# Attention and gated memory on eight cores: fp32 projections of shifted inputs, with later products spread between the row maxima

## The chip, the cores and the metric

The kernel runs on all 8 cores of one Trainium2 chip. Each core has a TensorE (PE), VectorE (DVE), ScalarE (ACT), GpSimd (POOL) and a SyncE (SP) that here only issues DMAs. The cores don't talk to each other. The metric is the device time of the slowest core in microseconds.

## What is computed

Sixteen batches of 256 x 256 go through two residual layers. The first is attention with one extra key per query, its own:

```python
query = seq2 + b_self
key = jnp.concatenate([seq1 + b_prev, seq2 + b_self], 1)
value = jnp.concatenate([seq1, seq2], 1)
q = (query @ Wq + bq).reshape(b, l2, H, DH).transpose(0, 2, 1, 3)
k = (key @ Wk + bk).reshape(b, l1 + l2, H, DH).transpose(0, 2, 1, 3)
v = (value @ Wv + bv).reshape(b, l1 + l2, H, DH).transpose(0, 2, 1, 3)
score_prev = jnp.einsum('bhqd,bhkd->bhqk', q, k[:, :, :l1]) * SCALE
score_self = (q * k[:, :, l1:]).sum(-1, keepdims=True) * SCALE
score_prev = jnp.where(mask[:, None, None, :], score_prev, -jnp.inf)
weights = jax.nn.softmax(jnp.concatenate([score_prev, score_self], -1), axis=-1)
attn = jnp.einsum('bhqk,bhkd->bhqd', weights[..., :-1], v[:, :, :l1])
attn = attn + weights[..., -1:] * v[:, :, l1:]
x = x + attn @ Wo + bo
```

The second layer (gates, a moving average per channel, a memory over time, a layer norm) is the same before and after the change.

## The kernel before, in words

Each core takes two batches, b = 0 and 1. Everything is transposed: channels lie on the 128 partitions in two blocks (NB = 2), positions on the free axis. Every engine runs its own list of instructions in the order in which it is written, and semaphores join the lists.

**Projections.** Five products per batch: q and k from the shifted inputs, `ks` (the key of the query's own row), `vs` and `vp` (values of the own row and of the other sequence). Each is 2 x 2 blocks of 128 x 128 by 256. `split_product` (L383) makes every block from three matmuls in the type fp32r, on a top part and a rest of weights and inputs. The parts come from `cut` (L898, VectorE: mask the lower bits), `cut_copy` (L703, ScalarE) and `rest` (L903, VectorE, for two weights GpSimd L1282). The shifts b_self and b_prev are not added to the inputs; `bias_product` (L376) multiplies them with the weights, and the result goes into the bias.

**Stacks.** For the scores, q and k are split into three bf16 parts (high, middle, low; L708, L714, L912, L917), and DMAs lay six pairs of parts on the partitions of `q_stack` and `k_stack` (L302), so that one bf16 matmul over 96 rows is an fp32-like score for a head. A mask row and constant rows are added by DMAs on the SP queue (`other_rows`, L328), which waits for GpSimd to make them.

**Row maxima, then scores.** `max_scores` (L446) writes a head's 256 x 256 scores to one of two `m_bank`s, and VectorE's `maximum` (L941) takes the row maxima (688 ns each). After eight heads `top_parts` (L950 to L965) splits the maxima into three bf16 parts, `top_rows` (L455) transposes them, ScalarE copies (L739), and SP sends them into three more rows of `q_stack` (`stack_max`, L338). Then `scores` (L466) gives scores less the maximum in one of two `s_bank`s, ScalarE takes the exponential (L753), and `values` (L479) multiplies four heads with the values. TensorE's list has all sixteen maxima of batch 0, with bf16 filler matmuls (`keep_warm`, L411) between them, then the maxima of batch 1 alternating with the scores of batch 0, then the scores of batch 1 with single steps of batch 0's output between them. After that comes the second layer, from 78.5 us.

## Time and profile before

| | |
|---|---|
| median of 3 runs | 125.66 us (125.26 to 125.66) |
| the profiled execution | 125.37 us |
| its slowest core's span | 123.6 us (the others 121.6 to 122.7) |
| PE busy | 106.6 us, 86% |
| DVE busy | 82.8 us, 67% |
| ACT busy | 52.6 us, 43% |
| POOL busy | 40.1 us, 32% |
| mean granted TensorE clock of that core | 0.967 |

All rows are of the slowest core. A time of a row counts from the start of the span, and the profiled execution is 1.8 us longer than the span. Matmuls overlap, so a single one's duration is more than its pace; the chain shows the pace. An fp32 matmul has two instructions in the trace.

### The profile page before, as it was taken

To read this page: it belongs to the slowest core of one execution; us is meant where nothing else is said; L and a number is where in the kernel's file an instruction comes from. 1 tells how busy PE (TensorE), PEld (TensorE's weight loads), DVE (VectorE), ACT (ScalarE), POOL (GpSimd) and SP (SyncE) were. 2 spreads that over 40 slices of the span, in tenths; PEclk is the share of its full clock that TensorE was granted. 3 is DMA by queue.
4 is the path that set the end of the run, shared out by engine and by line. 5 is a ranking of instruction groups with operands and counts; after the bars stand their busy time and mean duration, and the time that the engine had idled before them with its cause. 6 is when DMAs were issued, how large, how long until landed. Compare 5 with 4: busy or idle time off the path is not lost.

```text
span 123.6 us, 1987 instructions; the slowest of 8 cores (121.6 to 123.6 us)
## 1 busy us (share of the span) xinstructions
PE 106.6 (86%) x701; PEld 76.9 (62%) x701; DVE 82.8 (67%) x186; ACT 52.6 (43%) x106; POOL 40.1 (32%) x57
## 2 busy tenths in 40 slices
PE   5899999996867979996899898797999999899830
PEld 1469999983622435452675465576779988798410
DVE  2389937519799897986685992156997266709671
ACT  4144686692651047784767541637311212020200
POOL 6427406000341003000039920008364828541120
PEclk9999999999995599999999999999999999999997
DMA  3894037877785000000000000000000000000202
GB/s 59 192 325 103 15 92 227 257 213 211 185 290 191 4 5 0 7 0 4 5 4 0 0 5 0 0 0 0 0 0 5 3 3 0 0 0 0 85 0 85
DMA packets 6905, 7.95 MB, mean 64 GB/s; under 512 B 1486, under 2 KB 4880, under 8 KB 6896
## 3 DMA queue, kind: packets, MB, share of 16 engines
q1 hardware_dynamic: 6688, 7.44, 21.1%
q0 software_dynamic: 208, 0.40, 1.2%
q8 instruction: 5, 0.08, 0.3%
q14 instruction: 4, 0.03, 0.1%
HBM read 4.03 MB, written 0.52 MB: 37 GB/s over the span
## 4 chain that ended last, share of the span: by engine, by line
PE 59%; DVE 15%; issue 10%; POOL 5%; DMA 3%; ACT 3%; POOLq 1%; DVEq 0%; SPq 0%; ACTq 0%
PE x_bank L390 8%; PE o_bank L479 7%; PE o_bank L372 6%; DVE row_max L941 6%; PE x_bank L372 6%; PE m_bank L446 5%; PE s_bank L466 5%; POOL qk_room L1325 4%; DMA soma_room<-in_wq 3%; PE m_bank L523 3%; PE m_bank L390 2%; PE s_bank L390 2%; PE o_bank L411 2%; DVE qf L1001 2%; PE m_bank L372 2%
## 5 line engine op out<-in xcount | busy, mean ns | idle before, releaser
L753 ACT ACTIVATE probs<-s_bank 128x512 f32<-128x512 f32 x32 | 18.4, 597 | 16.7 <-PE s_bank L466 16.4
L941 DVE TENSOR_REDUCE row_max<-m_bank 128x2 f32<-128x512 f32 x32 | 21.2, 688 | 6.2 <-PE m_bank L446 6.1
L446 PE MATMUL m_bank<-k_stack,q_stack 97*128 97x256 bf16 x64 | 14.1, 307 | 4.1 <-DVE row_max L941 3.5
L446 PEld LDWEIGHTS m_bank<-k_stack,q_stack 97*128 97x128 bf16 x64 | 4.7, 103 | 12.9 <-DVE row_max L941 10.6
L466 PE MATMUL s_bank<-q_stack,k_stack 100*128 100x256 bf16 x64 | 11.7, 274 | 0.9 <-ACT probs L753 0.7
L479 PE MATMUL o_bank<-probs,v_ones 128*32 128x256 f32 x128 | 8.6, 385 | 1.6 <-ACT probs L753 1.6
L1316 POOL TENSOR_TENSOR state_in<-far_in,mod_n 128x512 f32<-128x512 f32 (+1 forms) x4 | 4.6, 1168 | 12.0 <-DVE mod_n L1015 12.0
L466 PEld LDWEIGHTS s_bank<-q_stack,k_stack 100*128 100x128 bf16 x64 | 5.4, 99 | 4.6 <-ACT probs L753 2.9
L1325 POOL TENSOR_TENSOR qk_room<-qk_room 128x448 f32<-128x448 f32 (+2 forms) x6 | 5.9, 978 | 7.1 <-DVE qk_room L1044 7.0
L411 PE MATMUL o_bank<-warm 128*128 128x512 bf16 x18 | 6.9, 545 | 1.4 <-DVE warm L1104 1.4
L1325 POOL TENSOR_TENSOR qk_room<-qk_room,v_self 128x384 f32<-128x384 f32 (+3 forms) x8 | 5.9, 743 | 2.6 <-DVE v_self L1044 1.4
L479 PEld LDWEIGHTS o_bank<-probs,v_ones 128*32 128x32 f32 x128 | 3.3, 109 | 4.8 <-ACT probs L753 2.8
L411 PE MATMUL s_bank<-warm 128*128 128x512 bf16 x13 | 6.3, 485 | 0.0
L1334 POOL TENSOR_SCALAR soma_room<-blend,pow_col 128x256 f32<-128x256 f32 x2 | 1.1, 554 | 15.7 <-DVE blend L1176 15.7
L1306 POOL TENSOR_TENSOR self_pv<-v_self,self_p 128x512 f32<-128x512 f32 x2 | 2.5, 1242 | 9.4 <-issue 9.4
L1295 POOL TENSOR_TENSOR far_in<-consts,sp 128x768 f32<-128x768 f32 x1 | 1.5, 1491 | 12.0 <-DVE sp L1148 12.0
L411 PEld LDWEIGHTS o_bank<-warm 128*128 128x128 bf16 x18 | 2.2, 134 | 4.3 <-issue 2.2
L1001 DVE TENSOR_TENSOR_SCAN qf<-sp_u,x1t 128x256 f32<-128x256 f32 x4 | 4.7, 1210 | 0.0
L1329 POOL TENSOR_TENSOR rstd<-var_eps,minus_half 128x2 f32<-128x2 f32 x2 | 1.4, 706 | 8.7 <-DVE var_eps L1086 8.7
L1026 DVE SCALAR_TENSOR_TENSOR kf<-qf,x1t 128x512 f32<-128x512 f32 x2 | 1.6, 824 | 3.8 <-ACT qf L800 3.8
L703 ACT ACTIVATE x_top<-x_bits 128x512 fp32r<-128x512 f32 x4 | 2.5, 630 | 3.3 <-DVE x_bits L898 3.3
L975 DVE TENSOR_TENSOR den<-s_bank,self_p 128x16 f32<-128x16 f32 x2 | 0.3, 170 | 4.9 <-PE s_bank L488 4.9
(297 smaller groups left out, 282.0 us busy)
## 6 DMA issues: line engine op xcount, KB each, us to landing
q_stack<-qk_room SPq DMA_DIRECT2D x12, 128.0 KB, 2.9
k_stack<-qk_room SPq DMA_DIRECT2D x9, 128.0 KB, 2.4
x2t<-in_x2t SPq DMA_DIRECT2D x2, 256.0 KB, 5.5
xt<-in_xt SPq DMA_DIRECT2D x2, 256.0 KB, 6.1
wg<-in_wg SPq DMA_DIRECT2D x1, 512.0 KB
out<-result SPq DMA_DIRECT2D x2, 256.0 KB, 2.0
k_stack<-qk_room POOLq DMA_DIRECT2D x3, 128.0 KB, 3.3
soma_room<-in_wq SPq DMA_DIRECT2D x1, 256.0 KB, 3.9
```

What stands on the lines that cost most here:

```text
L372: ins = mm(dst, lhs(k), rhs(k), start=(k == (kbs[0] if first is None else first)), stop=(k == (kbs[-1] if last_of is None else last_of)))
L390: last = mm(dst[:, E * n:E * n + E], x[:, k, blk(n)], y[:, k, :], start=(k == 0 and i == 0), stop=(k == NB - 1 and i == 2))
L411: mm(dst[:, :], warm[:, 0:P], warm[:, :], start=True, stop=True)
L446: last = mm(dst[:, T * t:T * t + T], q_stack[b][rows, slot(h), blk(t)], k_stack[b][rows, slot(h), :], start=True, stop=True)
L466: last = mm(dst[:, T * k:T * k + T], k_stack[b][rows, slot(h), blk(k)], q_stack[b][rows, slot(h), :], start=True, stop=True)
L479: last = mm(dst[32 * j:32 * j + 32, T * (g % 2):T * (g % 2) + T], v_ones[b][:, k, h, :], probs[:, h % 8, k, :], start=(k == 0), stop=(k == ...
L523: last = mm(dst[:, T * e:T * e + T], wg[:, k, blk(e)], x1t[b][:, k, :] if k < NB else ctx_t[:, k - NB, :], start=(k == 0), stop=(k == 2 * ...
L753: fn(probs[:, h % 8, :, :], halves(bank_of[f"a{h}", b]), ACT.Exp).then_inc(probs_ready.sem, 1)
L941: v.reduce_max(row_max[b][:, :, h], halves(bank_of[f"m{h}", b]), AX.X).then_inc(max_ready.sem, 1)
L1001: last = v.tensor_tensor_scan(ctx_t[:, c, :], sp_u[:, 0:1].to_broadcast([P, T]), x1t[b][:, c, :], 0.0, ALU.mult, ALU.add)
L1316: last = g.tensor_tensor(state_in[:, lo:hi, :], far_in[:, lo:hi, :], mod_n[:, k, :].unsqueeze(1).to_broadcast([P, hi - lo, D]), ALU.mult)
L1325: g.tensor_tensor(rows, rows, near_p[n % len(near_p)][:, :, 0:CH - n], ALU.add).then_inc(near_added.sem, 1)
```

## The change

- The input shifts are added to the inputs on VectorE (`shifted`), and the five products of a batch are plain fp32 matmuls: four of 256 columns each, instead of twelve in fp32r. All cuts, rests and bias products are gone.
- The high part of q and k is taken by ScalarE straight from PSUM, in halves; the middle part's rest is a `scalar_tensor_tensor` on VectorE from PSUM. The scale is applied in the exponential. GpSimd makes the two low parts of batch 1.
- Six products stand ahead of the first maximum (q, k, ks, vp of batch 0, q and k of batch 1). The other four are cut into 16 quarters, one after each of the maxima 0 to 11 and 13 to 16, in place of the fillers. At the start 14 fillers stand instead of 7 and 5.
- All 32 maxima and 32 scores are one loop in which the scores follow `LAG` = 14 heads behind. The scores 6 to 17 go round three banks. `values` is split into two halves.
- The constant rows go by ScalarE's queue (batch 0) and GpSimd's (batch 1), the mask rows by GpSimd's, the rows of the maxima by ScalarE's. Five of the later weights are loaded between the stacks of the batches, four after the first rows of maxima have landed.
- The small functions of the time constants stand at the start, the softmax of `blend` before the maxima.

```diff
+LAG = 14
+THREE = range(6, 18)
+WARM = 14
...
+        uses = [("q0", 0, x_bank[0], (q_ready, 0, 1)), ("q1", 0, x_bank[1], (q_ready, 0, 1)),
+                ("k0", 0, s_bank[0], (k_res_made, 0, 1)), ("k1", 0, s_bank[1], (k_res_made, 0, 2)),
+                ("ks", 0, o_bank[0], (self_prod_ready, 0, 1)), ("vp", 0, o_bank[1], (v_ready, 0, 1)),
+                ("q", 1, s_bank[0], (q_ready, 1, 1)), ("self", 0, x_bank[1], (self_score_ready, 0, 1)),
+                ("k", 1, s_bank[1], (k_res_made, 1, 2)), ("ks", 1, o_bank[0], (self_prod_ready, 1, 1)),
+                ("vs", 0, x_bank[0], (v_self_ready, 0, 1)), ("self", 1, o_bank[1], (self_score_ready, 1, 1)),
+                ("vs", 1, x_bank[1], (v_self_ready, 1, 1)), ("top0", 0, x_bank[0], (top_t_ready, 0, 1)),
+                ("vp", 1, x_bank[1], (v_ready, 1, 1))]
...
+        three = s_bank + [x_bank[1]]
+        uses += [(f"a{s % H}", s // H, three[s % 3] if s in THREE else s_bank[s % 2], (probs_ready, s // H, s % H + 1))
...
-            sp_eng.wait_ge(set_pool, POOL_ROWS)
-            other_rows(0)
-            other_rows(1)
-            stack_parts(sp_eng, 0, q_part, q_stack, (q_high, q_mid, q_low), q_stacked, 0)
-            stack_parts(sp_eng, 0, k_part, k_stack, (k_high, k_mid, k_low), k_stacked, 1, (1, 2))
+            stack_parts(sp_eng, 0, q_part, q_stack, (q_high, q_mid, q_low), q_stacked, 0, (0, 1))
+            stack_parts(sp_eng, 0, k_part, k_stack, (k_high, k_mid, k_low), k_stacked, 1, (1,))
+            stack_parts(sp_eng, 0, q_part, q_stack, (q_high, q_mid, q_low), q_stacked, 0, (2,))
+            stack_parts(sp_eng, 0, k_part, k_stack, (k_high, k_mid, k_low), k_stacked, 1, (2,))
+            for name, dst in loads_rest[:5]:
+                load(dst, name, loaded_rest)
             stack_parts(sp_eng, 1, q_part, q_stack, (q_high, q_mid, q_low), q_stacked, 0)
             stack_parts(sp_eng, 1, k_part, k_stack, (k_high, k_mid, k_low), k_stacked, 1)
-            for name, dst in loads_rest:
+            sp_eng.wait_ge(max_stacked[0][0], 16)
+            for name, dst in loads_rest[5:]:
                 load(dst, name, loaded_rest)
...
+            def by_block(name, done, b, weights, rows, es):
+
+                for e in es:
+                    if b == 0:
+                        bank(f"{name}{e}", b)
+                    elif e == 0:
+                        bank(name, b)
+                    product(block_of(name, b, e), lambda k: weights[:, k, blk(e)], lambda k: rows[:, k, :], range(NB))\
+                        .then_inc(done.sem, 1)
...
+            after_max = {**quarters(0, ks_of, 1), **quarters(4, vs_of, 0), **quarters(8, vs_of, 1),
+                         **quarters(13, vp_of, 1)}
+            after_score = {5: [lambda: top_rows(0, 1)], 12: [lambda: top_rows(1, 0)],
+                           20: [lambda: top_rows(1, 1)], 21: [blend_rows], 22: [lambda: sums_natural(0)],
+                           23: [output_bias], 25: [lambda: attended(0)], 27: [lambda: attention_out(0)],
+                           29: [lambda: hidden(0)], 30: [lambda: input_gate(0)]}
+            for n in range(B * H + LAG):
+                if n >= LAG:
+                    s = n - LAG
+                    scores(s // H, s % H)
+                if n < B * H:
+                    max_scores(n // H, n % H)
+                    if n in after_max:
+                        product_of, b, ns, ks = after_max[n]
+                        product_of(b, ns, ks)
+                    if n == 9:
+                        top_rows(0, 0)
+                    if n == 12:
+                        self_of(1)
+                if n >= LAG:
+                    if s >= 5 and s % 4 in (1, 2):
+                        values((s // 4 - 1) // 4, (s // 4 - 1) % 4, s % 4 - 1)
+                    for stage in after_score.get(s, ()):
+                        stage()
...
+            def whole_q(b):
+                wait(act, q_res_made, b, NB)
                 for e in range(NB):
...
+                wait(act, top_t_ready, b, e + 1)
+                dst = q_stack[b][TOP_ROW:TOP_ROW + NPARTS, :, :].rearrange("r (h e) t -> r h e t", e=NB)[:, :, e, :]
+                act.dma_start(dst, top_t[b][:, e, :]).then_inc(max_stacked[e][b], 16)
...
+            def shifted(dst, whole, name, loaded, ready, b):
+
+                dve.wait_ge(loaded[b], 16)
+                for k in range(NB):
+                    last = v.tensor_scalar(dst[b][:, k, :], whole[b][:, k, :], col(name, k), None, ALU.add)
+                last.then_inc(ready[b], 1)
+
+            def middle(b, name, bias, part, res, high, res_made, mid):
+
                 if b:
                     wait(dve, mid, b - 1, 1)
-                v.tensor_tensor(res[ALL], whole[b][ALL], part[b][0], ALU.subtract).then_inc(res_made.sem, 1)
+                for e in range(NB):
+                    wait(dve, high, b, e + 1 if b == 0 else NB)
+                    v.scalar_tensor_tensor(res[:, e, :], block_of(name, b, e), bias[:, e:e + 1], part[b][0][:, e, :],
+                                           ALU.add, ALU.subtract).then_inc(res_made.sem, 1)
...
+            for n in range(B * H):
+                maximum(n // H, n % H)
+                if n == 1:
+                    middle_k(1)
+                if n == 5:
                     self_products(1)
...
+            constant_rows(pool, 1)
...
+            masked_rows(pool, 0)
+            masked_rows(pool, 1)
             stack_parts(pool, 0, k_part, k_stack, (k_high, k_mid, k_low), [k_high_stacked], 1, (0,))
...
+            lower(q_part, q_res, q_mid, q_low)
             step(g.tensor_tensor(far_in[:, :, :], c_far_e, sp[:, 0:D].unsqueeze(1).to_broadcast([P, 6 * CH, D]),
                                  ALU.mult))
             assert done[0] == POOL_FAR
 
+            lower(k_part, k_res, k_mid, k_low)
```

TensorE's list up to the first maxima, before. The names in it: `cols` are the shifts, `soma_room`, `mixed` and `gate_room` hold Wq, Wk and Wv:

```order
L411 MATMUL o_bank1<-warm 128x512 x7
L372 MATMUL o_bank0<-cols,soma_room 128x1 x4
L411 MATMUL o_bank1<-warm 128x512 x5
L390 MATMUL x_bank0<-x2_rest0,wq_top 128x256
L390 MATMUL x_bank0<-x2_top0,wq_rest 128x256
L390 MATMUL x_bank0<-x2_top0,wq_top 128x256
...
L372 MATMUL o_bank1<-cols,mixed 128x2 x4
...
L446 MATMUL m_bank0<-k_stack0,q_stack0 128x256 x2
L411 MATMUL s_bank1<-warm 128x512
L446 MATMUL m_bank1<-k_stack0,q_stack0 128x256 x2
```

And after:

```order
L398 MATMUL o_bank1<-warm 128x512 x14
L368 MATMUL x_bank0<-queries0,soma_room 128x256 x2
L368 MATMUL x_bank1<-queries0,soma_room 128x256 x2
L368 MATMUL s_bank0<-keys0,mixed 128x256 x2
L368 MATMUL s_bank1<-keys0,mixed 128x256 x2
L368 MATMUL o_bank0<-queries0,mixed 128x256 x4
L368 MATMUL o_bank1<-gate_room,xt0 128x256 x4
L368 MATMUL s_bank0<-queries1,soma_room 128x256 x4
L368 MATMUL s_bank1<-keys1,mixed 128x256 x4
L434 MATMUL x_bank1<-head_of,self_prod 128x8 x4
L450 MATMUL m_bank0<-k_stack0,q_stack0 128x256 x2
L368 MATMUL o_bank0<-queries1,mixed 128x256
```

The bias product between the fillers is gone, q and k of batch 0 get a bank per block, and a quarter follows each maximum.

ScalarE's list from the first input part to the self scores, before (`qk_room` holds the bf16 parts, `self_pv` and `attn` the rests):

```order
L708 ACTIVATE qf0<-x_bank0,bias_q 128x256 x2
L714 ACTIVATE qk_room0<-qf0 128x512
L714 ACTIVATE qk_room0<-self_pv 128x512
L703 ACTIVATE wv_top<-temporal 128x512
L708 ACTIVATE kf0<-x_bank1,bias_kp 128x256 x2
L714 ACTIVATE qk_room0<-kf0 128x512
L714 ACTIVATE qk_room0<-attn 128x512
L708 ACTIVATE qf1<-m_bank0,bias_q 128x256 x2
L714 ACTIVATE qk_room1<-qf1 128x512
L714 ACTIVATE qk_room1<-self_pv 128x512
L708 ACTIVATE kf1<-m_bank1,bias_kp 128x256 x2
```

And after, from the constant rows on:

```order
L299 DMA q_stack0<-one_row 1x16x256
L299 DMA k_stack0<-minus_rows 3x16x256
L703 ACTIVATE qk_room0<-x_bank0,cols 128x256
L703 ACTIVATE qk_room0<-x_bank1,cols 128x256
L697 ACTIVATE qk_room0<-self_pv 128x512
L703 ACTIVATE qk_room0<-s_bank0,cols 128x256
L703 ACTIVATE qk_room0<-s_bank1,cols 128x256
L697 ACTIVATE qk_room0<-attn 128x512
...
L713 ACTIVATE v_ones0<-o_bank1 128x32x16
L703 ACTIVATE qk_room1<-s_bank0,cols 128x256 x2
L718 ACTIVATE self_score0<-x_bank1 128x32
L697 ACTIVATE qk_room1<-self_pv 128x512
```

The copies of the high parts read PSUM (`x_bank`, `s_bank`) instead of `qf` and `kf`, and the self scores of batch 0, which wait for TensorE, now stand in the middle of the work on batch 1's q.

The SP queue after its first loads, before:

```order
L326 DMA q_stack<-one_row 1x16x256
L326 DMA k_stack<-minus_rows 3x16x256
L326 DMA k_stack<-mask_rows 1x16x256
...
L302 DMA q_stack<-qk_room 16x8x512 x6
L302 DMA k_stack<-qk_room 16x8x512 x3
L302 DMA q_stack<-qk_room 16x8x512 x6
L302 DMA k_stack<-qk_room 16x8x512 x6
L307 DMA wo<-in_wo 128x512
...
L307 DMA wg<-in_wg 128x1024
L338 DMA q_stack<-top_t 3x8x256 x4
```

And after:

```order
L316 DMA q_stack<-qk_room 16x8x512 x5
L316 DMA k_stack<-qk_room 16x8x512 x2
L316 DMA q_stack<-qk_room 16x8x512
L316 DMA k_stack<-qk_room 16x8x512
L321 DMA wo<-in_wo 128x512
...
L321 DMA wg<-in_wg 128x1024
L316 DMA q_stack<-qk_room 16x8x512 x6
L316 DMA k_stack<-qk_room 16x8x512 x6
L321 DMA wsoma<-in_wsoma 128x512
...
L321 DMA gamma_beta<-in_gamma_beta 128x512
```

The six constant and mask rows are gone from it, and the loads of the later weights stand between the two batches and behind a wait.

## Rows read from the trace of the kernel before

**Rows 1.** windows of the slowest core: engine busy us (instructions), clock, DMA

```profile
27.00:44.00 17.00, 13.54 (x73) 6.88 (x71) 14.95 (x30) 5.30 (x12) 2.99 (x2) 0.80 0.59 171
44.00:56.40 12.40, 11.41 (x110) 5.83 (x109) 10.25 (x27) 8.81 (x18) 1.06 (x1) 1.00 0.01 2
56.40:78.50 22.10, 19.36 (x169) 12.03 (x166) 15.02 (x38) 11.75 (x24) 8.23 (x13) 1.00 0.01 3
78.50:123.60 45.10, 37.34 (x210) 30.71 (x210) 27.25 (x64) 11.41 (x25) 17.72 (x20) 0.98 0.03 12
```

**Rows 2.** chain that ended last: start us, duration us, engine, tile, line

```profile
9.21 2.56 PE x_bank L390 x12
...
21.87 1.40 PE o_bank L390 x12
...
23.27 0.79 PE o_bank L430 x8
...
71.61 1.00 PE o_bank L479 x16
...
80.18 1.73 PE x_bank L372 x8
```

**Rows 3.** timeline of PE: start us, duration us, line, operation

```profile
1.45 3.17 PE L411 MATMUL o_bank<-warm 128*128 128x512 bf16 x7 [1.45 <-DVE warm L1104]
...
16.41 0.28 PE L390 MATMUL m_bank<-x_rest,wq_top 128*128 128x256 f32 x1
...
26.83 0.39 PE L446 MATMUL m_bank<-k_stack,q_stack 97*128 97x256 bf16 x2
...
43.84 0.38 PE L466 MATMUL s_bank<-q_stack,k_stack 100*128 100x256 bf16 x2
...
50.56 0.39 PE L466 MATMUL s_bank<-q_stack,k_stack 100*128 100x256 bf16 x2
```

**Rows 4.** timeline of DVE, same columns

```profile
6.68 0.43 DVE L898 TENSOR_SCALAR x_bits<-x2t 128x512 int32<-128x512 int32 x1 [0.35 <-DMA x2t<-in_x2t]
...
8.45 1.49 DVE L898 TENSOR_SCALAR x_bits<-xt 128x512 int32<-128x512 int32 x1 [0.22 <-DMA xt<-in_xt]
...
13.91 1.16 DVE L1136 TENSOR_SCALAR sp_u<-sp_u 128x18 f32<-128x18 f32 x1
...
29.07 0.87 DVE L935 SCALAR_TENSOR_TENSOR self_prod<-x_bank,bias_ks,qf 128x256 f32<-128x256 f32 x2
...
34.45 2.49 DVE L941 TENSOR_REDUCE row_max<-m_bank 128x2 f32<-128x512 f32 x4
...
56.45 0.69 DVE L941 TENSOR_REDUCE row_max<-m_bank 128x2 f32<-128x512 f32 x1 [0.97 <-PE m_bank L446]
```

**Rows 5.** timeline of ACT, same columns

```profile
2.75 0.22 ACT L812 ACTIVATE sp_u<-sp_t 128x18 f32<-128x18 f32 x1 [0.74 <-DVE sp_t L1106]
...
13.12 0.82 ACT L708 ACTIVATE qf<-x_bank,bias_q 128x256 f32<-128x256 f32 x2
...
13.97 0.63 ACT L714 ACTIVATE qk_room<-qf 128x512 bf16<-128x512 f32 x1
...
26.50 1.28 ACT L834 ACT_TABLE_LOAD   x1
...
47.93 0.36 ACT L739 ACTIVATE top_t<-x_bank 24x256 bf16<-24x256 bf16 x1
```

**Rows 6.** timeline of POOL, same columns

```profile
13.76 1.28 POOL L1282 TENSOR_TENSOR wv_rest<-gate_room,temporal 128x512 fp32r<-128x512 f32 x1 [2.03 <-DVE temporal L898]
...
18.67 1.71 POOL L302 DMA_DIRECT2D k_stack<-qk_room  x3 [3.63 <-ACT qk_room L714]
```

**Rows 7.** timeline of the SP queue, same columns

```profile
11.76 0.63 SPq L326 DMA_DIRECT2D q_stack<-one_row  x1
...
16.02 3.80 SPq L302 DMA_DIRECT2D q_stack<-qk_room  x6
```

**Rows 8.** DMA issues of the page: KB each, median us to landing

```profile
q_stack<-qk_room SPq DMA_DIRECT2D x12, 128.0 KB, 2.9
```

More of the change, by code:

```diff
@@ L95, in part_of @@
             return two[:, n % 2, :].rearrange("p (k t) -> p k t", k=NB)
-        wq_parts, wk_parts, wv_parts = ([sb(f"w{n}_{part}", [P, NB, E], F32R) for part in ("top", "rest")]
-                                        for n in "qkv")
         wo, wsoma, wtemp, wout = (sb(n, [P, NB, E]) for n in ("wo", "wsoma", "wtemp", "wout"))
@@ L140, in build @@
         xt, x2t = each("xt", [P, NB, T]), each("x2t", [P, NB, T])
-        x_parts, x2_parts = ([[sb(f"{n}_{part}{b}", [P, NB, T], F32R) for part in ("top", "rest")] for b in range(B)]
-                             for n in ("x", "x2"))
+        keys, queries = each("keys", [P, NB, T]), each("queries", [P, NB, T])
         x_bits, x2_bits = sb("x_bits", [P, NB, T]), sb("x2_bits", [P, NB, T])
@@ L283, in halves, with block_of @@
             return bank[:, :].rearrange("p (n t) -> p n t", n=NB)
+        def block_of(name, b, n):
+            return halves(bank_of[name, b])[:, n, :] if b else bank_of[f"{name}{n}", b][:, 0:T]
         def over_blocks(row):
@@ L646, in output_bias @@
                 last.then_inc(set_pe, 1)
-            values(0, 3)
-            between = {1: [lambda: top_rows(1, 1)], 2: [lambda: sums_natural(0)], 3: [blend_rows], 4: [output_bias],
-                       7: [lambda: attended(0)], 9: [lambda: attention_out(0)],
-                       12: [lambda: hidden(0)], 14: [lambda: input_gate(0)]}
-            for h in range(H):
-                scores(1, h)
-                if h >= 5 and h % 4 == 1:
-                    values(1, h // 4 - 1)
-                for stage in between.get(h, ()):
-                    stage()
@@ L658, in _, with quarters @@
-            values(1, 3)
+            pe.wait_ge(set_dve, 1)
+            for _ in range(WARM):
+                keep_warm(o_bank[1])
+            pe.wait_ge(loaded_wq, 16)
+            q_of(0)
+            pe.wait_ge(loaded_wk, 16)
+            k_of(0)
+            ks_of(0)
+            pe.wait_ge(loaded_wv, 16)
+            vp_of(0)
+            q_of(1)
+            k_of(1)
+            pe.wait_ge(loaded_ident, 48)
+            self_of(0)
+            def quarters(first, product_of, b):
+                return {first + NB * n + k: (product_of, b, (n,), (k,)) for n in range(NB) for k in range(NB)}
@@ L660, in _ @@
+            for k in range(NB):
+                values(1, 3, k)
             sums_natural(1)
@@ L1293, in _, with lower @@
             pool.wait_ge(loaded_consts, 32)
-            pool.wait_ge(set_dve, DVE_BIAS + 2)
+            pool.wait_ge(set_dve, DVE_SOFT)
+            def lower(part, res, mid, low):
+                wait(pool, mid, 1, 1)
+                g.tensor_tensor(part[1][2], res[:, :, :], part[1][1], ALU.subtract).then_inc(low.sem, 1)
+            lower(q_part, q_res, q_mid, q_low)
             step(g.tensor_tensor(far_in[:, :, :], c_far_e, sp[:, 0:D].unsqueeze(1).to_broadcast([P, 6 * CH, D]),
```

423 lines of the change are left out of this document (150 added, 273 removed).

## The prediction

> **What bounds the kernel now.** I read the windows by stage first, then the chain that ended last, then the timeline of each engine where the chain changes hands. From 27.0 to 44.0 us TensorE is busy 13.54 us of 17.0 at a mean granted clock of 0.80, while VectorE is busy 14.95 [rows 1]. From 44.0 to 56.4 both are nearly full, and from 56.4 to 78.5 TensorE carries 19.36 of 22.1 us. The last 45.1 us are not touched by the edit. So what can be won lies before 78.5 us: in the time to the first row maximum (its scores start at 26.83), in the 17.0 us from there to the first score with the maximum folded in (43.84) [rows 3], and in the 12.6 us from there to the last maximum (56.45) [rows 4].
>
> Two facts set the first part. TensorE runs the first product at its low level, 1.2 GHz: 12 matmuls of 256 columns take 2.56 us at 9.21, a pitch of 0.213, and 1.40 us, a pitch of 0.117, at 21.87 [rows 2]; the pace changes only around 16.4 [rows 3]. And the split parts wait for VectorE and ScalarE, which both work on every input.
>
> **Part 1, to the first maximum.** A product now costs four fp32 matmuls instead of twelve split ones: 1.73 us against 1.40 at full clock, both in the trace [rows 2], so each is 0.33 us dearer and ten are 3.3 us dearer. But only q0, k0, ks0, vp0, q1 and k1 stand before the first maximum, where nine stood; vs0, ks1 and vs1 move behind it, with vp1, in quarters. The two bias products go as well. The cuts and rests on the inputs go; instead VectorE adds a column per half. Take x2t0 landed at 6.68 as now [rows 4]; a 512-wide pass took 0.43, so two 256-wide ones about 0.5: queries ready at 7.2. Fourteen fillers at the pace of seven in 3.0 us end at 7.4 [rows 3], if the clock is low, sooner if not. xt0 landed at 8.45 [rows 4], keys ready at 9.0. Then TensorE, at full clock, goes 7.4, 9.1 (q0), 10.9 (k0), 12.6 (ks0), 14.3 (vp0), 16.1 (q1), 17.8 (k1), and with 0.79 for the self scores [rows 2] 18.6.
>
> That is the end only if the parts are stacked by then. ScalarE's high part of q0 (0.41 per half [rows 5]) ends at 9.5, q's middle copy (0.63 [rows 5]) at 10.7, k's high at 11.4, k's middle at 12.6; VectorE's two lower parts end at 13.3. SP issues at 0.63 us each (six in 3.80 [rows 7]): three from 9.5, two from 11.4, two of k from 12.7, one of q's low from 13.9 and the ninth and last, k's low, from 14.6. With 2.9 from issue to landing [rows 8] that is 17.5. Margin 1.1 us. The constant rows, 4.3 us of SP's queue at present (11.76 to 16.02 [rows 7]), would have stood in front of this; on ScalarE's queue they take an estimated 1.5 us from about 6.0, before q0's first half is there at 8.3. ScalarE's three table loads stay 1.28 us each [rows 5], but two now stand ahead of these rows: the first function ends at 2.97 [rows 5], and 2.97 + 1.28 + 0.2 + 1.28 + 0.2 = 5.9. The cover is 0.8 us. First maximum: 18.6 against 26.83, a gain of 8.2.
>
> POOL's three issues for k's high part took 1.71 us while VectorE subtracted [rows 6]: 0.57 each, as SP's. [...]
>
> **Part 2, to the first score.** Fourteen maxima precede it instead of eighteen. Four maxima take 2.49 us in a row, a pitch of 0.61 [rows 4]: 8.5. VectorE also has the middle of k1 (0.9), the self products of batch 1 (0.87 [rows 4]) and the top parts (1.0). A new wait stands on ScalarE: `self_scores(0)` is between the high part of q1 and its middle copy, so the middle of q1, the whole q1 and the high part of k1 queue behind TensorE's self scores: 18.7 + 0.2 + 0.55 + 0.82 + 0.82 = 21.0, and VectorE, done with two maxima at 20.2, waits 0.8 for it. Sum 12.1, so about 31.1. TensorE's own work, 14 pairs at 0.22 (two passes of 256 columns at little less than the 0.117 above), 13 quarters at 0.43, 1.0 for the rest, is 9.7 and lies beside. The maxima's row needs the top rows: ready at 28.0, copied at 28.6, and the DMA took at most 2.3 us (copy over at 48.29 [rows 5], used at 50.56 [rows 3]): 30.9, just hidden. First score 31.1 against 43.84.
>
> **Part 3, 18 maxima with 18 scores.** TensorE: 36 pairs at 0.23, three quarters, seven halves of values at 0.5 (sixteen passes are 1.00 [rows 2]), two transposes: 13.5. VectorE: 18 maxima at 0.61, two sets of top parts: 12.6. ScalarE about 13, with 0.6 to 0.8 for each DMA issue that it takes over from SP. Before, TensorE filled 92% of such a stage [rows 1]: 14.7. One new stall: `top_rows(0, 1)` stands after score 5, score 8 needs it, and copy plus DMA are 2.7 us, while TensorE has 1.4 us of work between; the third bank does not help there. I price it at 0.6, half of 1.3, since ScalarE catches up meanwhile; 0 and 1.3 are its ends. Last maximum 46.4.
>
> **Part 4, the scores left.** 22.1 us now [rows 1]. Two scores and half a group of values fewer are 1.0; of 2.7 idle I take off 0.8, as the halves come sooner: 20.3, ends 19.3 and 21.1. 66.7, against 78.5 before. The 45.1 after it stay: a span of 111.8. The profiled execution lasted 125.37 with a span of 123.6, so add 1.8; the median of the runs is 0.3 above it. **Forecast 113.9 us.**
>
> **Rivals.** (a) The gain stops at the first maximum. Two banks for maxima keep TensorE and VectorE in lockstep, sixteen quarters put 6.9 us on TensorE where one product of 1.40 stood, ScalarE has more in order; then the rest lasts as before: 125.66 - 8.2 = 117.5. For it: 92% of 44.0 to 56.4 is full already. Against it: TensorE was idle 3.5 of the 17.0 us from 27.0 and spent more on fillers, so the quarters find room, and its clock of 0.80 there.
> (b) The clock comes late on one core, as here at 16.4: half pace from 7.4 to 16.4 loses 4.5 us, 118.4. Against it: fourteen fillers without the gap of the bias product ahead of q0.
> (c) Slower than before. The clock stays at its low level, 1.2 GHz, until the first score: the 10.4 + 0.8 + 9.7 us of TensorE before it double, 2.4 of that hidden under VectorE: +18.5, 132.4. It decides for slower once over 11.8 us are lost, so only if the low level lasts through most of both parts. Against it: fp32 products ran at full pace at 80.18 [rows 2].
> (d) VectorE blocked by GpSimd. An 18-wide operation took 1.16 us at 13.91 [rows 4], ending with GpSimd's subtraction of 1.28 from 13.76 [rows 6], and a 512-wide pass that takes 0.43 at 6.68 took 1.49 at 8.45. Batch 1's two lower parts and the far factors now run on GpSimd until about 25.7, half a microsecond ahead of the first top parts; late, they hold the top rows 1.5 us: 115.4. [...]
> (e) More is gained: no stall at the ninth score (-0.6), part 4 at its low end (-1.0), and fillers that lift every core's clock early, so that the slowest span is 1.0 nearer to the other cores': 111.3.
> (f) The change isn't what it says: parts wait for SP all the same, for example at 1 us per issue. Then nine issues from 9.5 end at 18.5, the last lands at 20.4, 1.8 later than TensorE is ready: 115.7.
>
> **Numbers.** Forecast 0.55; (a) 0.16, (b) 0.07, (c) 0.03, (d) 0.06, (e) 0.10, (f) 0.03. 110.5 to 118.5 holds about 8 in 10 with the tails of each. A measurement tells 0.5% here. Slower takes (c) and a little of what I cannot name: 0.04; within 0.5% 0.02; faster 0.94.
>
> **What would show it.** In the trace after: L368 pairs at 1.73 per product from about 7.4 (else b or c); first L450 at 18.6 (later with SP idle: f); one stall of about 0.8 at VectorE's `attn` from k_high; first L470 at 31.1; a gap ahead of the ninth score; last row maximum at 46.4; from there 65 us to the end. The forecast fails if the first maximum is later than 21, or if the stage from it to the last is longer than 29.

## The result, and the profile after

The changed kernel took **131.15 us** (median of three runs, 130.76 to 131.91) against 125.66: slower, ratio 1.046 with a 95% interval of 1.038 to 1.054. I had forecast 113.9. Its profiled execution lasted 130.76, with a span of 128.9.

The first view to open is the list of cores with their mean granted clock (changed kernel):

```profile
core 0: 125.8 us, clock 0.827
core 1: 128.1 us, clock 0.820
core 2: 125.8 us, clock 0.829
core 3: 128.4 us, clock 0.820
core 4: 128.8 us, clock 0.812
core 5: 128.9 us, clock 0.812
core 6: 126.4 us, clock 0.826
core 7: 127.5 us, clock 0.820
```

Before, the eight stood at 0.965 to 0.989. The windows of the slowest core, 5, show where it changes (columns as in rows 1: PE, PEld, DVE, ACT, POOL busy us and instructions, granted clock, DMA share, GB/s):

```profile
8.00:10.00 2.00, 2.00 (x11) 1.77 (x10) 1.00 (x4) 0.95 (x2) 1.71 (x2) 1.00 1.01 304
10.00:12.00 2.00, 2.00 (x10) 1.73 (x10) 0.94 (x3) 1.36 (x3) 0.69 (x2) 0.99 1.05 167
12.00:14.00 2.00, 2.00 (x9) 1.71 (x8) 1.90 (x5) 1.36 (x3) 1.87 (x5) 0.81 1.14 151
14.00:16.00 2.00, 2.00 (x10) 1.68 (x9) 1.70 (x7) 0.44 (x3) 0.21 (x1) 0.81 1.10 272
```

From about 12 us the clock is 0.81 of full, and it does not come back above that to the last instruction; stretches of the low level lie inside (0.57 and 0.52 from 22 to 26 us). 0.81 is neither of the two levels of the kernel before (1.2 and 2.4 GHz). The timeline of PE shows what that does to equal products (start us, duration, line, operation):

```profile
1.45 5.11 PE L398 MATMUL o_bank<-warm 128*128 128x512 bf16 x14 [1.45 <-DVE warm L1095]
7.38 1.96 PE L368 MATMUL x_bank<-queries,soma_room 128*128 128x256 f32 x8 [0.82 <-DVE queries L888]
9.18 1.89 PE L368 MATMUL s_bank<-keys,mixed 128*128 128x256 f32 x8
10.91 2.06 PE L368 MATMUL o_bank<-queries,mixed 128*128 128x256 f32 x8
...
14.89 2.28 PE L368 MATMUL s_bank<-queries,soma_room 128*128 128x256 f32 x8
16.99 2.27 PE L368 MATMUL s_bank<-keys,mixed 128*128 128x256 f32 x8
...
21.08 0.42 PE L450 MATMUL m_bank<-k_stack,q_stack 97*128 97x256 bf16 x2 [0.87 <-DMA q_stack<-qk_room]
```

From start to start, the product at 9.18 (k of batch 0) takes 1.73 us and the one at 14.89 (q of batch 1) 2.10: 1.73 / 2.10 is 0.82. By stage (the rows start at the first maximum, the first score, the last maximum and the end of the values of batch 1), core 5:

```profile
21.10:34.90 13.80, 13.38 (x65) 9.24 (x66) 11.26 (x24) 4.45 (x10) 5.84 (x6) 0.74 0.58 145
34.90:53.10 18.20, 16.87 (x135) 9.03 (x137) 13.66 (x30) 11.57 (x23) 1.06 (x1) 0.81 0.21 60
53.10:76.10 23.00, 22.08 (x160) 12.59 (x160) 11.73 (x29) 9.94 (x20) 8.05 (x13) 0.81 0.01 1
76.10:128.90 52.80, 45.58 (x210) 37.04 (x210) 27.34 (x64) 11.48 (x25) 17.35 (x20) 0.79 0.03 11
```

Against [rows 1] this says two things. The values of batch 1 are done at 76.1, where the same stage ended at 78.5 before: even so, the new order is 2.4 us ahead there. Then the end stage, untouched by the edit and with the same 210 matmul instructions, lasts 52.8 us instead of 45.1. The net loss appears in work that was not edited.

**The same kernel without the low clock.** I ran the changed kernel again in later groups (all runs below), and some executions kept their clock. This one (e5) took 117.72 us with a span of 115.9. Its slowest core, 3, by the same stages:

```profile
21.70:34.50 12.80, 11.71 (x64) 8.36 (x65) 10.94 (x24) 3.13 (x6) 4.30 (x5) 0.87 0.60 141
34.50:51.30 16.80, 14.76 (x135) 8.09 (x137) 13.59 (x31) 11.28 (x23) 1.06 (x1) 1.00 0.22 65
51.30:71.00 19.70, 18.69 (x160) 10.97 (x153) 12.38 (x29) 10.04 (x20) 8.06 (x13) 1.00 0.01 1
71.00:115.90 44.90, 37.16 (x210) 30.71 (x210) 27.36 (x64) 11.47 (x25) 17.53 (x20) 0.99 0.03 13
```

This splits the miss. The low clock costs 13.0 us of span (128.9 - 115.9): 1.0, 1.4, 3.3 and 7.9 in the four stages, less 0.6, as the first maximum came 0.6 earlier on the core at the low clock. The other 4.1 us (115.9 against my 111.8) are errors in my pricing of the new order; they come up below.

### The profile page after: what moved, and what is told of

It is laid out like the page before. It is cut to its first block, busy times and chain, and to the rows that moved or that the text cites. A ratio compares the mean times of both kernels' runs of the same rounds, so it can differ in the third digit from the quotient of the medians.

```text
span 128.9 us, 1829 instructions; the slowest of 8 cores (125.8 to 128.9 us)
## 1 busy us (share of the span) xinstructions
PE 115.9 (90%) x634; PEld 80.9 (63%) x634; DVE 74.7 (58%) x178; ACT 48.4 (38%) x99; POOL 41.7 (32%) x63
## 4 chain that ended last, share of the span: by engine, by line
PE 66%; DMA 10%; DVE 7%; issue 7%; SPq 4%; ACT 3%; POOLq 1%; POOL 1%; DVEq 0%
PE x_bank L368 11%; PE o_bank L483 8%; PE o_bank L368 7%; PE m_bank L450 6%; PE s_bank L470 5%; DMA q_stack<-qk_room 5%; PE m_bank L368 4%; DMA x2t<-in_x2t 4%; PE m_bank L528 3%; PE o_bank L528 3%; SPq L316 3%; DVE row_max L929 3%; PE s_bank L368 3%; DMA q_stack<-top_t 2%; PE s_bank L570 2%
## 5 line engine op out<-in xcount | busy, mean ns | idle before, releaser
L740 ACT ACTIVATE probs<-s_bank 128x512 f32<-128x512 f32 x28 | 16.2, 597 | 14.2 <-PE s_bank L470 13.4
L483 PE MATMUL o_bank<-probs,v_ones 128*32 128x256 f32 x128 | 11.6, 444 | 0.7 <-ACT probs L740 0.7
L450 PEld LDWEIGHTS m_bank<-k_stack,q_stack 97*128 97x128 bf16 x64 | 6.7, 112 | 6.0 <-DVE row_max L929 1.8
L1297 POOL TENSOR_SCALAR soma_room<-blend,pow_col 128x256 f32<-128x256 f32 x2 | 0.9, 476 | 18.6 <-DVE blend L1137 18.6
L483 PEld LDWEIGHTS o_bank<-probs,v_ones 128*32 128x32 f32 x128 | 2.8, 114 | 4.8 <-issue 2.8
L368 PE MATMUL o_bank<-queries,mixed 128*128 128x256 f32 x16 | 5.7, 479 | 0.0
L368 PE MATMUL x_bank<-gate_room,x2t 128*128 128x256 f32 x16 | 5.7, 440 | 0.0
L368 PE MATMUL s_bank<-keys,mixed 128*128 128x256 f32 x16 | 4.2, 408 | 0.0
L368 PEld LDWEIGHTS o_bank<-queries,mixed 128*128 128x128 f32 x16 | 3.4, 238 | 0.4
```

The source lines that it names most:

```text
L368: ins = mm(dst, lhs(k), rhs(k), start=(k == (kbs[0] if first is None else first)), stop=(k == (kbs[-1] if last_of is None else last_of)))
L450: last = mm(dst[:, T * t:T * t + T], q_stack[b][rows, slot(h), blk(t)], k_stack[b][rows, slot(h), :], start=True, stop=True)
L483: last = mm(dst[32 * j:32 * j + 32, T * (g % 2):T * (g % 2) + T], v_ones[b][:, k, h, :], probs[:, h % 8, k, :], start=(k == 0), stop=(k == ...
L740: fn(probs[:, h % 8, :, :], halves(bank_of[f"a{h}", b]), ACT.Exp, scale=SCALE).then_inc(probs_ready.sem, 1)
```

## The experiments

Ratios are to the kernel before, run beside. For kernels that kept the clock in some executions they compare those; e17 and e18 fell every time, and theirs are of fallen executions. Where few kept it, the time given is the median of all. A "fall" is an execution in which at least one core's mean clock is under 0.85. The cores were never alone in it: every time it was 0 with 1, 2 with 3, 4 with 5 or 6 with 7, both or neither. The first two groups of runs came from one chip, the third, fourth and fifth each from another; which chip made the first measurement is not on record.

| kernel | fills | falls / executions | pairs fallen | us at full clock | us with a fall |
|---|---|---|---|---|---|
| before (beside all of these) | 7+5 | 0 / 54 | 0 | 124.7 to 127.2 | |
| changed, first measurement | 14 | 3 / 3 | 12 of 12 | | 130.8 to 131.9 |
| changed (e5, e13, e18) | 14 | 3/4, 3/5, 6/6 | 3, 6, 23 | 117.7 to 118.5 | 128.9 to 131.4 |
| changed, 10 fillers (e8) | 10 | 1 / 5 | 1 | 117.0 to 118.7 | 129.3 |
| changed, 7 fillers (e1, e14) | 7 | 0/4, 0/4 | 0 | 117.0 to 117.9 | |
| 7 fillers and one more edit (e10, e11, e12) | 7 | 8/8, 11/11, 5/6 | 13, 16, 8 | 118.3 | 129.6 to 132.7 |
| zero weights (e2) | 14 | 0 / 4 | 0 | 117.7 to 118.5 | |
| zero fillers (e6) | 14 | 4 / 5 | 6 | 118.8 | 129.2 to 131.7 |
| fp32r passes (e3) | 14 | 4 / 6 | 4 | 118.3, 118.5 | 129.6 to 131.1 |
| before, fp32 products (e4, e15) | 7+5 | 0/10, 0/4 | 0 | 125.9 to 128.5 | |
| before, 14 fillers (e7) | 14+5 | 0 / 10 | 0 | 125.0 to 126.1 | |
| before, both (e9) | 14+5 | 5 / 6 | 6 | 125.8 | 138.7 to 139.0 |
| cut weights (e16) | 14 | 0 / 4 | 0 | 119.8 to 121.5 | |
| same pause, whole weights (e17) | 14 | 7 / 7 | 25 | | 132.6 to 134.9 |

### First group: who brings the clock down

My first theory was the fp32 products by themselves; its rivals were the fillers, density whatever the numbers, and new waits instead of the clock.

**e1, seven fillers.**

```
-WARM = 14
+WARM = 7
```

> The changed kernel with 7 fillers at its start instead of 14; nothing else is touched. In the changed kernel the granted clock is 0.81 on all eight cores from about 12 us to the end, and 52.1 us pass from the sums of batch 1 (76.8) to the end, where the kernel before needs 44.5. Theory 1 (the fp32 products on all cores bring the clock down): still 0.81 from 11 to 14 us on, 129 to 133 us. Rival 1 (the 14 fillers in a row do it): the clock stays at 0.95 or more after 12 us, and the time is 116 to 120. Rival 3 (the clock is beside the point, waits and late transfers are the loss): 0.81 or not, within 1% of the changed kernel.

117.48 us, ratio 0.936 (0.931 to 0.941), all cores at 0.98 to 1.00. Theory 1 misses here, and so does the rival that the clock is beside the point. One thing besides the number of fillers changed: the first product takes 2.6 to 3.8 us on all eight cores, against 1.9 to 2.0 with fourteen fillers, so it runs at the low pace in part or in whole. Core 0:

```profile
6.93 3.46 PE L368 MATMUL x_bank<-queries,soma_room 128*128 128x256 f32 x8 [2.32 <-DVE queries L888]
10.22 1.89 PE L368 MATMUL s_bank<-keys,mixed 128*128 128x256 f32 x8
```

**e2, zero weights.**

```
-product(..., lambda k: weights[:, k, blk(e)], ...)
+product(..., lambda k: zeros[:, :], ...)
```

> The changed kernel, all ten projections with a block of zeros as their stationary operand: the same matmuls, order and waits, but what they compute is left out (q, k and v are the biases alone). Theory 1, if what the fp32 products draw is the cause: the clock stays at 0.95 or more past 12 us, and the time is 115 to 119 (the order alone, without the low clock). Rival 2 (how densely matmuls stand, whatever they multiply): 0.81 from about 12 us, 130 to 132. Rival 3 (transfers that land late, new waits): 129 to 132 at any clock.

118.3 us, ratio 0.941 (0.934 to 0.947), 0.976 to 0.991: the same fourteen fillers and the same matmuls in the same order, and no fall. (q, k and v are the biases alone here.) Had it fallen as often as e3 next to it, four of six, four executions without a fall would have a chance of about 1%. So what the products carry matters, not their count alone.

**e3, fp32r passes.**

```
-mm(dst, lhs(k), rhs(k), ...)
+for i in range(4):
+    mm(dst, w_round[:, k, 0:P], x_round[:, k, :], ...)
```

> The changed kernel, each fp32 matmul of the ten projections replaced by four fp32r matmuls of 256 columns, all with the same two operands (the first input and the first weight, rounded once on VectorE, which costs it about 0.9 us more at the start): as many columns pass TensorE in about the same time, but in the format of the kernel before; q, k and v are not computed. Theory 1 in the form that fp32 itself is the cause: the clock stays at 0.95 or more, 116 to 120 us. Rival 2 (density of passes over real numbers, in either format): 0.81 from 11 to 14 us, 129 to 133.

Four falls in six, 129.6 to 131.1, the other two at 118.3 and 118.5. (q, k and v are not computed.) Neither expectation in full: fp32r, the format of the parts in the kernel before, does not protect, but single pairs fell where in the first measurement all four had. Its list of cores is the clearest view of the pairing:

```profile
core 1: 114.9 us, clock 0.987
core 2: 127.6 us, clock 0.826
core 3: 127.3 us, clock 0.828
core 4: 114.1 us, clock 0.996
```

**e4, the kernel before with fp32 products.** `x` and `y` are the raw tiles, one matmul for three:

```
-for i, (x, y) in enumerate(((lt, rr), (lr, rt), (lt, rt))):
-    last = mm(..., x[:, k, blk(n)], y[:, k, :], start=(k == 0 and i == 0), ...)
+last = mm(..., x[:, k, blk(n)], y[:, k, :], start=(k == 0), ...)
```

> The kernel before, its ten projections as plain fp32 matmuls (4 instead of 12 each) of the raw weights and inputs; order, fillers, cuts and rests as they are. Theory 1: the clock falls to 0.81 between 11 and 20 us on all cores and stays; 3.3 us for ten products that are 0.33 dearer, part of it hidden, plus 7.6 in the end stage and some 3 to 6 ahead of it: 135 to 143. Rival 4 (it takes the new order, with fillers, products and quarters without gaps): the clock stays near 0.97 as before, 126 to 130.

126.35 us, ratio 1.006 (1.004 to 1.009), no fall in ten. Theory 1, that fp32 products are enough, does not hold on this chip. The dearer products cost 0.8 us where I had summed 3.3; why so little, no run here shows.

### Second group: the start

**e5, the changed kernel again.** No edit.

> The changed kernel as it is, beside the others on the same chip. With 7 fillers it took 117.5 us at a clock of 0.98 to 1.00; this one took 131.15 at 0.81 to 0.83. Theory 2 (its own start brings the clock down: 14 fillers and then fp32 products with no pause, all at full pace): 129 to 132 us, 0.81 from 11 to 14 us on at least one pair of cores in every run. Rival (it was the chip or the moment, the number of fillers has no part): 116 to 120 at 0.98 or more.

129.6 us, and three falls in four: cores 2 and 3 in one, 6 and 7 in another, 4 and 5 in the third. The execution at 117.72 had none. So the fall is a matter of chance for each pair and each execution, and one pair is enough, as the slowest core is the time.

**e6, zero fillers.**

```
-step(v.memset(warm[:, :], 1.0))
+step(v.memset(warm[:, :], 0.0))
```

> The changed kernel with the operand of its 14 fillers (and of the six at the end) zero instead of one; times and order of all matmuls are the same. If what the fillers themselves draw counts together with the products: the clock stays at 0.98, 117 to 119 us. If the fillers count only in that products then start at full pace on all cores at 7.4 us: 0.81 from about 12 us, 129 to 132.

Four falls in five, so fillers of zeros do not protect. That the fillers leave TensorE at full pace for the first product may still count.

**e7, the kernel before with fourteen fillers.**

```
-WARM, WARM_LATER = 7, 5
+WARM, WARM_LATER = 14, 5
```

> The kernel before with 14 fillers at its start instead of 7 (the bias product and the 5 later ones stand behind as now); its products are split, in the old order. Theory 2 in its wide form (fillers without a gap and then any dense products): 0.81 from 11 to 20 us, 131 to 138. In its narrow form (it takes the fp32 products as well, as four fp32r passes in their place brought only one pair of cores down, in most runs): 125 to 127 at 0.95 to 0.98. No gain is expected, as the first product waits for its inputs.

125.4 us, ratio 0.999 (0.996 to 1.002), no fall in ten: split products in the old order, at full pace on all eight cores from 8 to 9.5 us on, leave the clock alone on this chip.

**e8, ten fillers.** `WARM = 10`.

> The changed kernel with 10 fillers. Their end, 4.5 us at 7 and 6.6 at 14, would be at about 5.4, and a gap of 1.5 to 2 us stays ahead of the first product. If the full pace of the first products is what counts and ten fillers already bring it: 0.81, 129 to 132. If it is the length of work without a gap: 116 to 118.5, and the first maximum 0.5 to 1.5 earlier than with 7 where inputs are not the limit.

117.86 us, ratio 0.938 (0.930 to 0.946) without the one fall in five. The gap ahead of the first product is 1.1 to 2.2 us, about as expected, but one fall in five is not clear of either neighbour.

### Third group: both together, and three parts of the order

**e9, the kernel before with fp32 products and fourteen fillers.** The edits of e4 and e7.

> The kernel before with both fp32 products in place of the split ones and 14 fillers at its start: neither did anything to the clock alone (126.35 and 125.4 us, 0.95 to 0.98). Theory 3 (a pair of cores falls to 0.81 where both run real fp32 products at full pace within the first 12 us): if the products start at full pace here, some executions have a pair at 0.81 and last 136 to 140; the others 126. If the new order is needed as well (the bias products and the wait for the rests leave gaps of TensorE): 125.5 to 127 in all executions.

Five falls in six, 138.7 to 139.0, and 125.8 in the one without. The old order does it too. Its windows, core 4 (fallen):

```profile
12.00:14.00 2.00, 2.00 (x11) 1.77 (x10) 1.90 (x7) 1.59 (x4) 0.44 (x1) 1.00 0.03 6
14.00:16.00 2.00, 2.00 (x11) 1.74 (x10) 1.55 (x2) 0.78 (x2) 0.82 (x1) 0.95 0.12 19
16.00:18.00 2.00, 2.00 (x9) 1.72 (x8) 0.69 (x1) 1.97 (x5) 0.00 (x0) 0.81 0.37 85
```

Core 0 runs eleven matmuls in each of these windows, at 1.00 throughout. e4, e7 and e9 are a square of two switches (fp32 products, fourteen fillers), and only the corner with both fell. That both are needed is not shown by it: e9 ran on another chip than e4 and e7, and on that chip nearly everything with fp32 products fell:

**e10, later loads behind.**

```
-for name, dst in loads_rest[:5]:      (ahead of batch 1's stacks)
+for name, dst in loads_rest[:5]:      (behind them)
```

> The changed kernel with 7 fillers (117.5 us, ratio to before 0.936) and the five loads wo to wg put behind the stacks of batch 1 in SyncE's queue instead of ahead of them. If these loads are what makes the stacks land late (4.9 us from issue to landing, 2.9 before): landing about 3, the first maximum up to 0.8 us earlier on the cores where it waits for a stack (20.79 on core 0), SyncE's issues for batch 1 done 2.9 us earlier, 116.5 to 117.3. If the transfers of inputs and the stacks' own number are the cause: 117.5 within 0.4.

**e11, two banks.** `THREE = range(0)`.

> The changed kernel with 7 fillers and two banks for all scores; the third one of scores 6 to 17 is given up. My prediction gave the third bank no price of its own. If ScalarE (10 exponentials of 0.60 us there) is the limit of that stage anyway: 117.5 within 0.4. If TensorE waits for a free bank at each of these 12 scores, 0.1 to 0.3 us each: 118.7 to 121.

**e12, rows by SyncE.** Both `constant_rows` and both `masked_rows` ahead of SyncE's first `stack_parts`.

> The changed kernel with 7 fillers, and all six issues of constant and mask rows back at the head of SyncE's queue, behind its loads (4.3 us of that queue in the kernel before). SyncE is done with its loads at 8.7 us and first needed for a part at 10.9 to 12.5: 2 to 3.7 of the 4.3 are covered, so the stacks are 0.6 to 2.3 us late, and the time is 118 to 119.8. If ScalarE's own issues delay the high part of q as much: 117.5 within 0.4.

All three have 7 fillers, and fell in 24 of 25 executions, always on cores 4 to 7. In e11:

```profile
core 3: 114.4 us, clock 0.993
core 4: 128.0 us, clock 0.817
core 7: 128.5 us, clock 0.834
```

Neither seven fillers nor a slow first product is a sure cure, then: in e11 the first product takes 2.9 to 3.8 us on cores 4 to 7, and they fall all the same, only later, between 18 and 22 us. Whether the chip does this or the three small edits is open, as the plain version with seven fillers was not run there. None of the three times can be read from the whole. Cores 0 to 3 never fell there; their mean span over all executions is 114.9 (e11), 116.5 (e10) and 115.7 (e12), against 114.3 and 114.7 for the seven fillers elsewhere.

- e11: against those two, 0.2 to 0.6 later. The third bank is worth that at most.
- e12: with the rows on SyncE, 0.8 us later than e11 on the same chip. The rows' place, with the third bank kept in e12, is worth at least that, at the low end of what I expected.
- e10: 1.6 us later than e11, though the median stack lands earlier. DMA issues, with median us to landing, e10 on core 2:

```profile
q_stack<-qk_room SPq DMA_DIRECT2D x12, 128.0 KB, 3.1
k_stack<-qk_room SPq DMA_DIRECT2D x9, 128.0 KB, 3.2
```

The changed kernel has 4.9 and 3.9 on its page. But these medians mix both batches, and only batch 1 gains. On cores 0 to 3 the medians of batch 1's stacks are 2.3 to 2.5 us in e10 against 3.6 to 5.2 in e11; batch 0's, issued before any of the five loads in both, are 3.3 to 4.4 against 3.2 to 4.1. So the first maximum, which needs batch 0's, did not come earlier (20.34 to 21.57 against 20.34 to 21.28). The loads, moved back, instead go out beside the first maxima's row, which takes 4.22 us from 30.17 (a later such row 2.13), and the first score waits for it (same core):

```profile
34.44 0.39 PE L470 MATMUL s_bank<-q_stack,k_stack 100*128 100x256 bf16 x2 [1.61 <-DMA q_stack<-top_t]
```

No wait ahead of the first maximum went, and a wait ahead of the first score came. The edit's order of the loads is the better one.

### Fourth and fifth group: chip, fillers, bits

**e13, the changed kernel a third time.** No edit.

> The changed kernel as it is, once more, beside three others on the same chip. So far it took 131.15 (all eight cores at 0.81 in each of three executions) and, later, 129.6 (one pair of cores at 0.81 in three of four executions, none in the fourth, 117.7). Theory 3 (its first 20 us bring single pairs of cores down, by chance, and chips differ in how often): 128 to 132 in most executions, always whole pairs (0 and 1, 2 and 3, 4 and 5, 6 and 7). Against it: a core at 0.81 whose neighbour is at 0.98.

**e14, seven fillers again.** As e1.

> The changed kernel with 7 fillers, once more. It stood at 117.5 with no core at 0.81 in four executions, but three kernels that differ from it only in banks, in five loads or in who issues rows fell to 129.6 to 132.6 in 24 of 25. If those edits did it: 117 to 118.5 here. If it is the chip: the executions fall here when the changed kernel next to it falls, somewhat less often or later (17 to 21 us instead of 12).

**e15, the kernel before with fp32 products again.** As e4.

> The kernel before with fp32 products and its own 7 and 5 fillers, once more: 126.35, never at 0.81, in ten executions, while with 14 fillers on another chip five of six fell to 138.8. If the number of fillers makes the difference: 126 to 127 here as well. If the chip does: 136 to 139 in some executions, on whole pairs.

On one chip: the changed kernel falls in three of five (117.97 and 118.48 else), seven fillers in none of four (117.74, ratio 0.939, 0.934 to 0.945), fp32 products in the old order in none of four (126.7, ratio 1.012, 1.007 to 1.016). With the first two groups: fourteen fillers six falls in nine, seven none in eight. The fillers do count on these two chips; the variants on the third say how far that carries.

**e16, cut weights.** On VectorE, for each of the three weights, and TensorE waits for it:

```
+v.tensor_scalar(wq[ALL].bitcast(I32), wq[ALL].bitcast(I32),
+                TOP_BITS, None, ALU.bitwise_and).then_inc(weights_cut, 1)
```

> The changed kernel, its three projection weights with their low 12 bits set to zero in place ahead of the products (three passes on VectorE of about 0.45 us each; the outputs lose precision by that): same matmuls, order and fillers. With zero weights no core fell. If what falls the clock depends on the bits that the products carry, and the parts of the kernel before, which have these bits cleared, are spared by that: 0.98 in all or nearly all executions, 117.5 to 119.5. If real numbers of any precision do it: falls as often as the changed kernel next to it, 129 to 133.

120.18 us, ratio 0.962 (0.955 to 0.969), no fall in four; the outputs lose precision. But the cut of `wv` waits for its load, and everything behind it on VectorE too, so that TensorE pauses before q1; two explanations were left.

**e17, same pause, whole weights.** `TOP_BITS` becomes `-1`: the same pass, and no bit is changed.

> The kernel of the cut weights with a mask of all ones: the same three passes on VectorE and the same pause of TensorE before q of batch 1 (2.5 to 2.8 us between 15 and 18 us), but the weights keep all their bits. With the bits cut, no execution had a core at 0.81 (119.8 to 121.5, four executions). If the bits that the products carry spared it: pairs at 0.81 here about as often as in the changed kernel beside it, 131 to 134. If the pause spared it: 119.8 to 121.5 in all executions while the changed kernel beside it falls in some. If neither of the two falls here, the question stays open.

**e18, the changed kernel a fourth time.** No edit.

> The changed kernel as it is, beside the one with the pause, to tell what this chip does: 128 to 132 with whole pairs of cores at 0.81 in about half of the executions or more (three of three, three of four and three of five so far), and 117.5 to 118.5 in the others.

Both fell in every execution: 134.42 (ratio 1.069, 1.062 to 1.075) and 130.41 (1.042, 1.039 to 1.046). The pause does not protect. In e17 core 5 falls before the pause has begun:

```profile
10.00:12.00 2.00, 2.00 (x10) 1.76 (x10) 0.47 (x2) 0.00 (x0) 0.29 (x1) 0.98 1.12 150
12.00:14.00 2.00, 2.00 (x9) 1.69 (x8) 0.94 (x3) 1.22 (x3) 0.00 (x0) 0.81 1.13 122
```

The same core in e16, with the same matmuls in its queue:

```profile
10.00:12.00 2.00, 2.00 (x11) 1.77 (x10) 0.00 (x0) 0.00 (x0) 0.65 (x2) 1.00 1.16 170
12.00:14.00 2.00, 2.00 (x12) 1.74 (x10) 1.21 (x3) 0.48 (x1) 0.00 (x0) 1.00 0.93 117
```

That points to the bits of the weights. It is not shown: e16 and e17 ran on different chips, and the changed kernel fell in three of five beside the one and in six of six beside the other. If cut weights fell as often as the changed kernel next to them, four executions without a fall would have a chance of 0.4 to the fourth power, 3%. And e3 speaks against low precision alone as a protection: both of its operands were rounded to fp32r, the type of the parts in the kernel before, and four of six fell. How many bits that rounding clears, no run here shows. Nor does the kernel before need this explanation on two of the chips, as e4 and e15 have its order with whole bits and never fell in fourteen. Its own 54 executions without a fall, on four chips, stay unexplained, though its split products fill TensorE from 12 to 20 us just as closely.

## Why the prediction was wrong

**The step that failed** is the clock that the whole sum stands on: "Then TensorE, at full clock, goes 7.4, 9.1 (q0), ...", and with it "The 45.1 after it stay". In its place all eight cores ran at 0.81 from about 12 us on, and the end stage took 52.8. I took each duration of fp32 matmuls from a place where they stand alone, with other work between (80.18 in rows 2), and never priced that all cores run them together, in a row, from 7 us on. I did have the granted clock in two rivals, b and c, but only its late rise to the high level at the start; c's 132.4 is near the result by accident, as its mechanism, 1.2 GHz until the first score, did not happen. That the ten products carry more real work was in my sum as 3.3 us of time and nothing else.

The Trainium skill has this ("TensorE: Matmul & The Clock Gate", the note on the peak-current limiter under "Seeing it yourself"): the clock goes to 13/16 on a whole die once three of its cores run dense matmuls, and depends on the data, as zeros do not trip it. The traces agree on the level (0.81), on its lasting and on zero weights (e2); an estimate from its 13/16, 45.1 / 0.8125, is 55.5 us for the end stage if TensorE bound all of it, against 52.8 here. They differ in two points, and there the measurement decides: the unit was a pair of cores, never a die, and the kernel before, as dense on all eight cores, kept 0.93 or more on every core in each of 54 executions.

**Point by point, by my own steps** (the execution of e5 at full clock, core 3; columns as in the timeline above):

```profile
7.11 1.97 PE L368 MATMUL x_bank<-queries,soma_room 128*128 128x256 f32 x8 [0.32 <-DVE queries L888]
9.57 1.97 PE L368 MATMUL s_bank<-keys,mixed 128*128 128x256 f32 x8 [0.50 <-DVE keys L888]
11.37 1.89 PE L368 MATMUL o_bank<-queries,mixed 128*128 128x256 f32 x8
...
16.55 1.89 PE L368 MATMUL s_bank<-keys,mixed 128*128 128x256 f32 x8
18.28 0.95 PE L434 MATMUL x_bank<-head_of,self_prod 128*128 128x8 f32 x8
21.73 0.38 PE L450 MATMUL m_bank<-k_stack,q_stack 97*128 97x256 bf16 x2 [2.49 <-DMA k_stack<-qk_room]
...
23.58 1.06 PE L368 MATMUL o_bank<-queries,mixed 128*128 128x256 f32 x2
24.43 0.63 PE L450 MATMUL m_bank<-k_stack,q_stack 97*128 97x256 bf16 x2
```

- *Products at 1.73, from 7.4, done at 18.6*: right. They end at 19.2 here (21.73 less the wait of 2.49); 0.5 of the 0.6 is keys that came late, k0 at 9.57 for 9.1.
- *First maximum 18.6, "margin 1.1 us"*: wrong, 21.73. The mis-sized term is the 2.9 us from issue to landing. SyncE issued the last part at 14.6 by my sum and by 15.2 in the trace, but it landed 6.4 us later, in this view of the chain:

```profile
15.21 6.43 DMA k_stack<-qk_room
```

  The 2.9 was the median of the kernel before (its slowest took 4.6), whose stacks go out from 16.0 on, after a stretch in which its DMA engines had almost nothing to do. The new ones go out from 9.6, and the engines are full. Before, then e5, both core 3; the last but one column is the DMA share:

```profile
14.00:16.00 2.00, 2.00 (x11) 2.00 (x11) 1.76 (x2) 0.77 (x2) 1.04 (x1) 1.00 0.11 19
14.00:16.00 2.00, 2.00 (x11) 1.77 (x10) 1.35 (x6) 0.00 (x0) 0.67 (x2) 1.00 1.10 238
```

  That the full engines are the reason is likely and not shown; the five loads are not, as with them moved back batch 0's stacks landed no sooner (e10). +3.1 us. My own sign of failure, a first maximum later than 21, is met by this alone, even in an execution that is faster than before.
- *To the first score, 12.5*: 12.8. (My terms add up to 12.1, which gives 30.7; the other 0.4 up to 31.1 stands in no term.) The wait of 0.8 for the high part of k1 did not come, as the first maximum was late enough for ScalarE. Instead the clock is at its low level for some of these products after the 2.5 us pause (0.87 in the mean), and quarters there take 0.85 (23.58 to 24.43) instead of 0.43. +0.3.
- *Eighteen maxima with eighteen scores, 15.3*: 16.8. TensorE is busy 14.76, where I had summed 13.5; the gap ahead of the ninth score is 0.98, inside my 0 to 1.3. +1.5.
- *Scores left, 20.3*: 19.7, -0.6. *End stage, 45.1*: 44.9 at full clock, -0.2.
- Sum 3.1 + 0.3 + 1.5 - 0.6 - 0.2 = 4.1, which is 115.9 - 111.8.
- *Constant rows off SyncE's queue*: right in kind, worth 0.8 us or a little more (e12). *Table loads at 1.28*: right, the last ends at 5.8. *Rival d, VectorE held by GpSimd*: one slow `top_part` of 0.84 us (at 37.89), no more. *Rival a* (117.5) is nearest to what the order gives at full clock, 117.7 to 118.5, but not for its reason: the gain did not stop at the first maximum.

**What stays open.** What brings a pair down: every fall had fp32 or fp32r products of real numbers and seven or more fillers, but the same kernels also ran without a fall. Why chips differ (with fourteen fillers all pairs fell in the first measurement, one or two at a time later), whether the old order with fp32 products and its own fillers would fall on the chip of the third group, and whether it is the bits of the operands that spare the split products; that last point has e16 for it, across two chips, and e3 against it. The version that I would keep is the one with seven fillers: 6.4% and 6.1% faster than before (e1, e14) with no fall in eight executions on two chips. On the third chip its close variants fell, at 3 to 5% slower than before, so it is no safe gain. A version with split parts in the new order was not tried.

## What to carry to other kernels

A product's price from a trace holds at the clock of that trace: when an edit makes all cores run real fp32 matmuls at once and without a gap, as here from 7 us on, forecast the untouched rest of the kernel at 0.81 as well, and give that case a chance of its own. Take a time to landing from a place where the DMA engines are as busy as they will be. Read the list of cores before any timeline, and measure on more than one chip: here the same kernel is 5.5% faster (two executions of e13) or 4.2% slower (e18) than before, by whether a pair of cores falls.

## What I had not expected

- The fall comes in pairs of neighbouring cores: 111 pairs in 57 later executions, and not one core without its neighbour.
- Fillers of zeros do not protect (4 of 5 fell), and fewer fillers of ones do less harm (6 of 9, 1 of 5, 0 of 8 with 14, 10 and 7, on two chips). With fourteen the first real product ran at full pace on all eight cores in every trace. That is not enough for a fall (the execution of e5 above), nor needed for one (e11).
- A pause of TensorE while it waits for stacks costs twice: 2.5 us of waiting in e5, and then quarters at 0.85 us instead of 0.43 until the clock is back.
